# A decoder layer on eight cores: attention steps laid out anew, head difference on GpSimd, loads in pieces

### What is the reference?

```python
# differential attention over 32 batches, 16 heads, two maps of width 4 each
a1 = sdpa(q[:, :, :, 0], k[:, :, :, 0])
a2 = sdpa(q[:, :, :, 1], k[:, :, :, 1])
o = a1 - lam * a2
o = _rms_norm(o, sub_norm_w, EPS) * (1.0 - LAMBDA_INIT)
x = _layernorm(x + o_heads_joined @ w_proj.T + b_proj)
# cross attention to 120 context rows, one head
x = _layernorm(x + softmax(x @ ctx.T) @ ctx)
# product-key feed-forward: batch norm over ALL rows, top 8 of key pairs, gelu, weighted sum
xn = (x - mean_over_rows) * rsqrt(var_over_rows + eps) * gamma + beta
...
x = _layernorm(x + ffn(x))
```

### Which lines change?

- The head difference: before, VectorE computed `od = a0 + neg_lam * a1` in one operation. Now GpSimd scales the reciprocal row sums of the second map by `neg_lam` (a new small operation, `lamrs_ok`), VectorE multiplies with them, and GpSimd adds the two halves.
- Small operations are moved to other slots on every engine. The split of q and that of k are now in different slots (k's middle and low parts in the next step), the four weighted sums stand in slots 0, 2, 4, 6 in place of two pairs, the turn back of slot 7 is in slot 1 of the next step, the head sums in slot 2, and x1's transpose, the cross attention and the second norm come one step earlier. The small products lie in other PSUM banks. LAST1 is 11, so there are 43 steps.
- Fillers in steps 5 to 8: up to two of 512 columns in a slot, where before there were eight of 256 columns in steps 5 and 6.
- w_q is loaded in 16 transfers over steps 9 to 24 and key_out in four over steps 25 to 28, where before they were one transfer in step 9 and four together in step 11.

```diff
-        LAST1 = 12
+        LAST1 = 11
...
-                if i == 9:
-                    sp.dma_start(wq_s[:, :, :], w_q.rearrange("(g k) d -> k g d", k=KD)).then_inc(wq_in, 16)
+                g = i - 9
+                if 0 <= g < 2 * PH:
+                    sp.dma_start(wq_s[:, g, :], w_q[KD * g:KD * g + KD, :]).then_inc(wq_in, 16)
...
-                if i == 11:
-                    key_loads(kout, key_out, kout_in)
+                jj = i - 9 - 2 * PH
+                if 0 <= jj < JJ:
+                    key_loads(kout, key_out, kout_in, range(jj, jj + 1))
...
+                b = i - 6
+                if live(b):
+
+                    pool.wait_ge(s1["rs_ok"], b + 1)
+                    second = rs[:, :, :].rearrange("p (b s) g -> p s b g", s=2)[:, 1]
+                    nc.gpsimd.tensor_scalar(second, second, neg_lam[:, :], None, ALU.mult).then_inc(s1["lamrs_ok"], 1)
...
+                b = i - 6
+                if live(b):
+
+                    pool.wait_ge(s1["oa_ok"], b + 1)
+                    a = oa[b % 2][:, :, :, :].rearrange("p (b s) g e -> p s b (g e)", s=2)
+                    nc.gpsimd.tensor_tensor(od[b % 2][:, :, :], a[:, 0], a[:, 1], ALU.add).then_inc(s1["od_ok"], 1)
...
-                dve.wait_ge(s1["rs_ok"], b + 1)
+                dve.wait_ge(s1["lamrs_ok"], b + 1)
+                wait(dve, s1["od_ok"], b - 1)
...
-                    if c == 0 and live(i - 6):
-                        head_sums(i - 6)
...
-                    if c == 1 and live(i - 6):
+                    if c == 2 and live(i - 6):
+                        head_sums(i - 6)
+                    if c == 3 and live(i - 6):
                         head_values(i - 6)
...
-                        nc.vector.scalar_tensor_tensor(od[b % 2][:, :, :], a[:, 1], neg_lam[:, :],
-                                                       a[:, 0], ALU.mult, ALU.add).then_inc(s1["od_ok"], 1)
...
+            def idle_slots(i, c):
+
+                if i in (5, 6) and c in (1, 5, 7):
+                    return [512, 512]
+                if i == 7 and c in (5, 7):
+                    return [512] * (1 + c // 7)
+                if i == 8 and c == 7 or i in (5, 6):
+                    return [256]
+                return []
...
-                    if i == 5 and c in (1, 3, 5, 6, 7) or i == 6 and c in (1, 3, 6):
-                        mm(st_bank[k % 2][:, 0:256], idle[:, 0:128], idle[:, 0:256], start=True, stop=True)
+                    if live(b):
+                        for n in idle_slots(i, c):
+                            mm(st_bank[k % 2][:, 0:n], idle[:, 0:128], idle[:, 0:n], start=True, stop=True)
...
-                    if c in (0, 4) and live(i - 5):
+                    if c in (0, 2, 4, 6) and live(i - 5):
                         weigh(i - 5, c // 2)
-                        weigh(i - 5, c // 2 + 1)
```

More of the change, by code:

```diff
@@ L352, in _, with key_loads @@
             sp.dma_start(bias_t[:, :], b_proj.unsqueeze(0).to_broadcast([T, D])).then_inc(sub_in, 16)
-            def key_loads(dst, src, s):
+            def key_loads(dst, src, s, parts=range(JJ)):
                 v = src.rearrange("(i jj j) d -> jj i (j d)", i=NK, jj=JJ)
-                for jj in range(JJ):
+                for jj in parts:
                     d = dst[NK * jj:NK * jj + NK]
@@ L409, in _ @@
                 piece(i, 3, c_all, ctx_in, rows_in, s1["pv2_ps"])
-                if i == B + 11:
+                b = i - 3
+                if live(b):
+                    sp.wait_ge(s1["nmT_ok"], b + 1)
+                    sp.dma_start(q4[b % DEEP][MAXROW:128:MAXSTEP, :, :], nmT[:, :]).then_inc(max_in, 16)
+                b = i
+                if live(b):
+                    sp.wait_ge(s1["lo_ok"], 2 * b + 1)
+                    wait(sp, s1["st_ps"], SLOTS * (b - DEEP + 1))
+                    turned(q4[b % DEEP][:, :, :], 0, b, qT_in)
+                if i == B + 10:
                     sp.wait_ge(s1["oa_ok"], B)
@@ L432, in _ @@
                     pool.wait_ge(sub_in, 32)
-                b = i - 7
+                    pool.wait_ge(lam_step, 5)
+                b = i - 1
+                if live(b):
+                    pool.wait_ge(s1["mid_ok"], 2 * b + 2)
+                    v = qk_parts[b % 2]
+                    nc.gpsimd.tensor_tensor(v[:, 1, :, K_LO, :], qk_rest[b % 2][:, 1, :, :], v[:, 1, :, MID_AT, :],
+                                            ALU.subtract).then_inc(s1["lo_ok"], 1)
+                b = i - 8
@@ new lines, in _ @@
+                if live(b):
+                    pool.wait_ge(s1["mv1_ok"], b + 1)
+                    nc.gpsimd.tensor_scalar(ve1[:, :], mv1[:, 1:2], EPS, 1.0, ALU.add, ALU.mult).then_inc(s1["ve1_ok"], 1)
+                    nc.gpsimd.tensor_scalar(nmu1[:, :], mv1[:, 0:1], -1.0, 0.0, ALU.mult, ALU.add).then_inc(s1["nmu1_ok"], 1)
+                    pool.wait_ge(s1["ve1_ok"], b + 1)
+                    wait(pool, s1["x1_late"], b - X1_LATE)
+                    nc.gpsimd.tensor_tensor(rstd1[:, :], ve1[:, :], neg_half[:, 0:1], ALU.pow).then_inc(s1["rstd1_ok"], 1)
+                    if b < X1_LATE:
+                        pool.wait_ge(s1["nmu1_ok"], b + 1)
+                        pool.wait_ge(s1["rstd1_ok"], b + 1)
+                        nc.gpsimd.tensor_scalar(x1[b % 4][:, :], y1[:, :], nmu1[:, :], rstd1[:, :], ALU.add,
+                                                ALU.mult).then_inc(s1["x1_ok"], 1)
@@ new lines, in _ @@
+                b = i - 10
+                if live(b):
+                    pool.wait_ge(s1["mv2_ok"], b + 1)
+                    nc.gpsimd.tensor_scalar(ve2[:, :], mv2[:, 1:2], EPS, 1.0, ALU.add, ALU.mult).then_inc(s1["ve2_ok"], 1)
+                    nc.gpsimd.tensor_scalar(nmu2[:, :], mv2[:, 0:1], -1.0, 0.0, ALU.mult, ALU.add).then_inc(s1["nmu2_ok"], 1)
+                    pool.wait_ge(s1["ve2_ok"], b + 1)
+                    wait(pool, s1["x2_late"], b - X2_LATE)
+                    nc.gpsimd.tensor_tensor(rstd2[:, :], ve2[:, :], neg_half[:, 0:1], ALU.pow).then_inc(s1["rstd2_ok"], 1)
+                    if b < X2_LATE:
+                        pool.wait_ge(s1["nmu2_ok"], b + 1)
+                        pool.wait_ge(s1["rstd2_ok"], b + 1)
+                        nc.gpsimd.tensor_scalar(x2_of(b), y2[:, :], nmu2[:, :], rstd2[:, :], ALU.add,
+                                                ALU.mult).then_inc(s1["x2_ok"], 1)
@@ L636, in _ @@
                         if b >= 2:
+                            act.wait_ge(qT_in[b % 2], 16 * (b // 2))
+                        copy(v[:, 0, :, Q_HI, :], by_map(qkv_ps[:, 0:D]).unsqueeze(2).to_broadcast([T, MAPS, 3, HD]))
+                    if c == 4 and live(b):
+                        if b >= 2:
                             act.wait_ge(kT_in[b % 2], 16 * (b // 2))
[L638 to L640 removed]
                         copy(v[:, 1, :, K_HI, :], by_map(qkv_ps[:, D:2 * D]).unsqueeze(2).to_broadcast(
@@ L643, in _ @@
                         copy(vp[b % 6][:, :, 0:E], qkv_ps[:, 2 * D:3 * D].rearrange("p (h e) -> p h e", e=E)).then_inc(s1["v_ok"], 1)
-                    if c == 5 and live(i - 5):
-                        weighted_values(i - 5)
+                    if c == 5:
+                        for lag, ps in ((3, "nmT_ps"), (8, "x1T_ps"), (9, "p2T_ps")):
+                            if live(i - lag):
+                                act.wait_ge(s1[ps], i - lag + 1)
+                    b = i - 3
+                    if c == 5 and live(b):
+                        wait(act, max_in, 16 * b)
+                        copy(nmT[:, :], nmT_ps).then_inc(s1["nmT_ok"], 1)
@@ L646, in _ @@
+                    b = i - 8
+                    if c == 5 and live(b):
+                        copy(x1T[:, :], x1T_ps).then_inc(s1["x1T_ok"], 1)
+                    b = i - 9
+                    if c == 5 and live(b):
+                        wait(act, s1["pv2_ps"], b)
+                        copy(p2T[:, :], p2T_ps).then_inc(s1["p2T_ok"], 1)
+                    b = i
                     if c == 6 and live(b):
                         act.wait_ge(s1["rest_ok"], b + 1)
-                        v = qk_parts[b % 2]
@@ new lines, in _ @@
+                    b = i - 6
+                    if c == 6 and live(b):
+                        act.wait_ge(s1["oss_ok"], b + 1)
+                        nc.scalar.activation(lnv[:, :], oss[:, :], ACT.Ln, scale=DOWN).then_inc(s1["lnv_ok"], 1)
+                        act.wait_ge(s1["lnv_ok"], b + 1)
+                        nc.scalar.activation(guess[:, :], lnv[:, :], ACT.Exp, scale=-0.5).then_inc(s1["guess_ok"], 1)
+                    if c == 7 and live(i - 5):
+                        weighted_values(i - 5)
@@ L670, in _ @@
+                    b = i - 11
+                    if c == 7 and 0 <= b < OWN:
+                        act.wait_ge(s1["xst_ok"], b + 1)
+                        act.wait_ge(s1["y1_ok"], i - 7 + 1)
+                        copy(x2t_own[:, b, :], x2T_ps).then_inc(s1["x2T_ok"], 1)
                 if i == 0:
```

(112 more changed lines are left out.)

259 lines of the change are left out of this document (59 added, 200 removed).

### What does the profiler show before the change?

One profiled execution on the slowest core, in us unless ns is written; L12 is line 12 of the kernel. 1 busy time (PEld: TensorE's weight loads), 2 busy tenths in 40 slices (PEclk: granted clock), 3 DMA queues, 4 the chain that ended last, 5 costly groups with the idle time before them and its releaser, 6 DMA issues.

```text
span 402.5 us, 13404 instructions; the slowest of 8 cores (394.1 to 402.5 us)
## 1 busy us (share of the span) xinstructions
PE 331.6 (82%) x4815; PEld 207.7 (52%) x4815; DVE 333.8 (83%) x1123; ACT 266.5 (66%) x761; POOL 206.4 (51%) x593
## 2 busy tenths in 40 slices
PE   8699999979999999999999999999999730025864
PEld 3344555545555556555555566556587510024764
DVE  5178798978999999999999999997455489999594
ACT  3335799878999899889988899889723631013310
POOL 1112145565678767777777867877763210472200
PEclk9699999998999999999999999999966885555558
DMA  2974774697947753554345434420000200000000
GB/s 62 188 135 100 99 143 84 127 171 92 169 82 96 107 119 81 102 117 107 80 95 110 92 82 85 82 54 5 3 2 0 104 1 1 0 2 5 2 5 29
DMA packets 90041, 30.38 MB, mean 75 GB/s; under 512 B 75768, under 2 KB 89080, under 8 KB 89848
## 3 DMA queue, kind: packets, MB, share of 16 engines
q1 hardware_dynamic: 89832, 29.45, 38.9%
q10 hardware_dynamic: 144, 0.07, 0.1%
HBM read 11.94 MB, written 0.26 MB: 30 GB/s over the span
## 4 chain that ended last, share of the span: by engine, by line
PE 51%; DVE 14%; ACT 14%; issue 12%; POOL 4%; DMA 2%; SPq 1%; POOLq 0%; DVEq 0%; ACTq 0%
PE psum L1210 13%; PE psum L1159 9%; ACT qk_parts L554 5%; ACT p L608 5%; PE psum L1241 4%; PE psum L1171 4%; DVE nmax L800 3%; PE psum L1216 3%; PE psum L1082 3%; PE psum L1272 3%; DMA bias_t<-in_L_attn_b_proj 2%; PE psum L1235 2%; PE psum L1328 2%; PE psum L1254 2%; DVE top L918 1%
## 5 line engine op out<-in xcount | busy, mean ns | idle before, releaser
L800 DVE TENSOR_REDUCE nmax<-psum 128x4 f32<-128x512 f32 x256 | 171.7, 676 | 12.3 <-PE psum L1210 11.1
L608 ACT ACTIVATE p<-psum 128x512 f32<-128x512 f32 x256 | 147.9, 610 | 16.5 <-PE psum L1216 15.3
L1210 PE MATMUL psum<-k,q 32*128 32x128 bf16 x1024 | 91.2, 215 | 10.6 <-ACT p L608 4.7
L1216 PE MATMUL psum<-q,k 32*128 32x128 bf16 x1024 | 93.9, 217 | 0.6 <-ACT p L608 0.5
L1210 PEld LDWEIGHTS psum<-k,q 32*128 32x128 bf16 x1024 | 55.6, 92 | 73.1 <-issue 38.7
L1159 PE MATMUL psum<-p,vp 128*32 128x256 f32 x1024 | 69.6, 389 | 0.2 <-ACT p L608 0.2
L1216 PEld LDWEIGHTS psum<-q,k 32*128 32x128 bf16 x1024 | 56.1, 93 | 3.6 <-ACT p L608 2.0
L479 POOL TENSOR_TENSOR qk_parts<-qk_rest,qk_parts 128x128 bf16<-128x128 f32 x32 | 14.6, 457 | 71.8 <-ACT qk_parts L554 71.8
L554 ACT ACTIVATE qk_parts<-psum 128x384 bf16<-128x384 f32 x64 | 27.9, 488 | 25.0 <-PE psum L1241 22.0
L1159 PEld LDWEIGHTS psum<-p,vp 128*32 128x32 f32 x1024 | 26.8, 110 | 18.5 <-ACT p L608 0.7
L1241 PE MATMUL psum<-w_qkv,xT_all 128*128 128x384 f32 x64 | 27.5, 512 | 0.0
(11 more groups left out here) (180 smaller groups left out, 740.6 us busy)
## 6 DMA issues: line engine op xcount, KB each, us to landing
xT_all<-in_xT SPq DMA_DIRECT2D x8, 256.0 KB, 3.6
x_all<-in_x SPq DMA_DIRECT2D x8, 256.0 KB, 3.3
cT_all<-in_ctxT SPq DMA_DIRECT2D x8, 240.0 KB, 3.7
c_all<-in_ctx SPq DMA_DIRECT2D x8, 240.0 KB, 3.7
iota_t<-const_iota SPq DMA_DIRECT2D x1, 1024.0 KB, 4.8
gel<-in_L_ffn_key_in SPq DMA_DIRECT2D x4, 128.0 KB, 8.1
k<-qk_parts SPq DMA_TRANSPOSE x32, 3.3
q<-qk_parts SPq DMA_TRANSPOSE x32, 3.5
```

The source lines that it names most:

```text
L608: nc.scalar.activation(p32[:, k, :], st_bank[k % 2][:, :], ACT.Exp, scale=SCALE).then_inc(s1["exp_ok"], 1)
L800: nc.vector.tensor_reduce(nmax[b % 2][:, MC * k:MC * k + MC], s_bank[k % 2][:, :].rearrange("q (g k) -> q g k", g=MC), AX.X, ALU.max, nega ...
L1210: last_s = mm(s_bank[at % 2][:, cols], q4[scored % DEEP][rows, slot, :], k4[scored % DEEP][rows, slot, :], start=True, stop=True)
L1216: last_st = mm(st_bank[k % 2][:, cols], k4[b % DEEP][rows, slot, :], q4[b % DEEP][rows, slot, :], start=True, stop=True)
```

### What were the times without the change?

| what | value |
|---|---|
| time, median of 3 runs | 405.04 us (402.49 to 407.95) |
| profiled execution, its own time | 404.25 us |
| its span, slowest core | 402.5 us (cores 394.1 to 402.5) |
| PE, DVE, ACT, POOL busy | 82%, 83%, 66%, 51% of the span |
| mean granted TensorE clock, slowest core | 0.888 |

### Did it help?

The edit cost 8.5% of the run time.

| | before | after |
|---|---|---|
| time, median | 406.5 us | 441.98 us |
| ratio after to before, 95% interval | | 1.0853 (1.0796 to 1.0909) |
| span of the slowest core, profiled run | 402.5 us | 438.4 us |
| span of the fastest core, profiled run | 394.1 us | 422.6 us |
| VectorE busy, slowest core | 333.8 us (83%) | 328.0 us (75%) |

The change made the kernel 8.5% slower, and every core of it is slower than every core of before. The head of the page of the kernel after, slowest core (core 3): busy time of each engine, then the clock and TensorE's busy tenths in 40 slices of 11 us.

A forecast was written before the change was run, and what follows sets the result against it. The prediction took VectorE, TensorE and ScalarE as all nearly full mid-attention, with TensorE still waiting on the other two. Its terms, 8 + 2 + 3 - 2 = 11 us less, gave 394 us, range 385 to 404 us.

The forecast's parts named there:

- TensorE's own work stays, so its waits of 0.74 us a step can come back; I take 0.3 us, 8 us in all.: Mid-attention: better order and spread weighted sums recover 0.3 us of TensorE's waits a step, 8 us over some 26 steps.
- The head difference gives VectorE 0.34 us a step.: Mid-attention: moving the head difference to GpSimd, with 2.2 us a step free, takes 0.34 us a step off VectorE.
- The danger: Attention steps: VectorE waits for scaled sums behind GpSimd's norm, 0.6 us a step, 16 us, giving 410 us; slower over 2%: 0.07.
- Small pieces give back 2 us at 84 to 92 us.: At 84 to 92 us, where transfers peak and TensorE is busy 5.75 of 8 us: smaller transfers recover 2 us.
- One step less in the run-out gives 3 us.: Run-out, where two cross attention exponentials are 5.7 us apart: one step less saves 3 us.
- More idle matmuls cost up to 2 us.: Fillers growing from 2,048 to 10,496 columns cost up to 2 us where slots have no room.

### Why was the prediction wrong?

The forecast was 394 us, from about 405; measured were 441.98 us against 406.5 us, 1.0853 times as long. Direction and size were wrong. A step here is one turn of the attention loop, in which each engine works on several batches; "undisturbed" is a core whose clock stayed full through the middle of the attention.

- **"TensorE's own work stays, so its waits of 0.74 us a step can come back; I take 0.3 us, 8 us in all."** This is the step that failed. The products stayed the same, their time did not. The change puts a group of other products into each of the 8 slots of a step, where there were five, and a return to the score products takes 0.33 us behind such a group, where a score slot takes 0.22 us without one; a weighted sum alone takes 0.57 us, a pair 1.00 us; the transposes, split over two places, 1.00 us in place of 0.76 us. TensorE's time without waits went from about 7.4 to 8.4 us a step. The full step went from 8.1 to 8.6 us, and the chain of waits lies on TensorE nearly throughout. **The main cause of the slower time is the new order of the step: of the 26.5 us that an undisturbed core loses up to the feed-forward, 19.7 us lie in steps 4 to 30. The largest part of it that the runs separate is TensorE's own time, which the even layout made the bound.** Two runs show that. With five idle products a step added to the kernel before, each behind a group, and nothing else changed, TensorE's own time went from 7.4 to 8.5 us, the step to 8.5 us and the time to 415.49 us (1.0302 of before). With 0.84 us a step taken out of TensorE's products in the changed kernel, the step on the one core with full clock fell from 8.6 to 8.3 us, and steps 4 to 30 took 5.6 us less. It did not fall to 8.1: the other 0.2 us are a second limit of the layout, with ScalarE, VectorE and TensorE in turn on the chain, whose exact wait stays open. Moving ScalarE's wait for the heads' transpose by a slot left the step at 8.6 us. No single part put back brings the time back: with the pairs alone restored the changed kernel took 437.29 us at steps of 8.6 us, since TensorE waited elsewhere for what the pairs saved, and splitting the pairs in the kernel before cost it almost nothing (406.65 us, 1.0076), as it still had time to spare.
- **The head difference gives VectorE 0.34 us a step.** VectorE's work fell by about 0.2 us a step (busy 33.7 of 40 us, from 37.6, in longer steps), but it was not what the step needed, and VectorE now waits 1.0 us a step for GpSimd's scaled sums. In the changed kernel the move costs every fourth step 0.6 us, when GpSimd's 1.27 us bias addition delays the sums; with the difference back on VectorE these steps were 8.6 us in place of 9.2, and the fastest core 4 us shorter. The danger had been named (VectorE held up by GpSimd's queue, 410 us), but for the norm in that queue, and priced at 0.6 us in each step; it came in one step of four, from the bias addition, and was the smaller part here. In the old layout it is dear: the head difference on GpSimd alone, nothing else changed, took 426.62 us (1.0588), with steps of about 10 to 12 us.
- **Small pieces give back 2 us at 84 to 92 us.** The stall is gone: TensorE was busy 7.89 of 8 us from 88 to 96 us at a clock of 1.00, where it had been busy 5.75 us at 0.92 from 84 to 92 us. Before, the step behind the large loads (step 11) took 8.2 to 12.2 us, by the core; after, it takes 9.2 or 9.3 us on every core. The direction of this term held for the slower cores; no run priced it alone.
- **One step less in the run-out gives 3 us.** Its last part, from the start of ScalarE's last logarithm of the head norm to the feed-forward's input, went from 24.5 us (290.3 to 314.8) to 22.7 us (318.6 to 341.3) on undisturbed cores. But the whole stretch from step 31 to that input went from 67.7 to 71.1 us, so no gain was left. Some 2 us of it is ScalarE's wait for the heads' transpose: with that wait one slot later the stretch took 68.4 to 69.6 us on all eight cores.
- **More idle matmuls cost up to 2 us.** Steps 4 to 6, in which most of them lie, took 8.1, 9.2 and 8.4 us against 7.2, 7.4 and 7.2 us, 3.9 us more. How much of it is the idle matmuls and how much the layout was not separated.
- **Not foreseen: the clock.** On two cores it was at 1.2 GHz from 20 to 50 us, which cost them 14 us in three steps, and the kernel's time is that of its slowest core. On four others it fell in the run-out, which cost them 6 to 10 us. The slowest core lay 15.8 us above the fastest, before it was 8.4 us. That accounts for some 7 us of the 36. The change also reorders SyncE's first transfers and waits; whether this starts the early fall was not tried.

On an undisturbed core the cost is 26.5 us up to the feed-forward: 12.4 us in steps 11 to 30 (about 3 of them the fourth steps, about 4 more TensorE's own time by the run that shortened its products), 7.3 us in steps 4 to 10, and 3.4 us each ahead of and behind them. The runs do not separate the rest.

### What carries over to other kernels?

Where an engine is over nine tenths busy, an even spread is not free: sum its time per step by groups, in the order in which they would stand, before moving work. Products on full rows and on 32 rows were cheaper here in few large groups than in many small ones, by about 1.0 us a step. A small operation moved to an engine with free time brings that engine's queue along: look for the longest operation there (here one of 1.27 us in every fourth step), not at the mean share. And keep the engines' layouts together: grouping TensorE's work again under the new order of the others was worse than both kernels (477.36 us).

### What did the runs show of the hardware?

- Leaving out half of the products that write different groups of 32 output partitions saved almost nothing: four products took 0.64 us, two took 0.63 us. Halving their columns took the four to 0.43 us. By the Trainium skill, "TensorE: Matmul & The Clock Gate", Part 3 on row and column tiling, small products in different column groups run at the same time; this trace agrees.
- TensorE time taken out can come with a lower clock. With the columns of the weighted sums halved, 0.84 us less work a step, all five executions took 534 to 540 us. In the profiled one TensorE of core 0 was busy 9.10 of 10 us from 60 to 70 us, where it was busy 9.82 of 10 us in the changed kernel (core 1); at 79 us the granted clock of core 0 fell to 0.50, it fell on seven of eight cores in the attention and stayed there, and the step went from 8.3 to 12.6 us. By the same page of the Trainium skill, Part 1, the clock is gated by TensorE's activity; these runs agree with that. The loss was larger than anything that the shorter products could give.
- At half clock TensorE was shown as busy 50.00 of 50 us with 451 records, at full clock 45.42 of 50 us with 664. A full busy share can be the low clock and not more work.
